# Wavelet stage written into the cross-attention's engine programs, the first batch's preparation between its chunks

## The chip, the cores and the metric

One core of a Trainium2 chip runs the whole layer in one launch. The metric is the device time in microseconds. The core has five engines with a program each: PE (matrix multiply), DVE (vector), ACT (activation), POOL (general) and SP (here only a queue of transfers). Each works through its own instructions in order, and they meet at semaphores. PE's clock has two granted levels in this trace, 1.0 (2.4 GHz) and 0.5 (1.2 GHz).

## What is computed

A decoder layer in three parts on x (16 batches of 256 rows, 128 wide). The change concerns the first and the opening of the second:

```python
x = layernorm(x + attn(x))        # 8 chunks of 512 rows, Haar wavelets, 3 levels
#   q, v = x @ W_q.T + b_q, x @ W_v.T + b_v
#   cq, cv = wavedec(q), wavedec(v);  mix = idwt(cq * cv * weights)
#   attn = mix @ W_out.T + b_out
x = layernorm(x + xattn(x, ctx, fside, mask))   # 16 heads, 1601 keys, per batch
#   logits = q k / sqrt(8) + (1 - mask) * -1e9;  p = softmax(logits) * fside
x = layernorm(x + ffn(x))         # 15 experts, top 3, and a shared one
```

## The kernel before

The program has three passes, one after the other: `wavelet_pass`, `cross_pass`, `experts_pass`. Each opens a scope of its own with its own SBUF buffers, PSUM banks, semaphores and a `Block`; at the end of a Block all five engines meet at a barrier before the next begins. The last pass is the same in both kernels.

**Wavelet pass** (lines 74 to 327). Eight chunks of 512 rows. Per chunk c: PE turns x (`turn`, L172), ACT copies it (L221), PE projects it to q and v (`project`, L189 and L190, 512 columns each), ACT copies both with their biases (L227, L229), DVE does 16 small wavelet operations (`wavelet`, L268 to L296), PE multiplies by W_out, adds bias and x (`finish`, L197 to L199: four tiles of three f32 products), and DVE normalises (`normalize`, L303 to L315) with a square root on ACT between (`root`, L233). POOL stores x1 to DRAM (L161). PE's order is turn(c+2), finish(c), project(c+2); DVE's is wavelet(c+1), normalize(c). `finish` writes one of two PSUM banks, `ps_o[u]`, so finish(c+1) doesn't wait for normalize(c). The loop over chunks is a hardware loop (`Fori`) over pairs.

**Cross pass.** A main loop over 16 batches, 4 head groups and 13 key tiles is laid out by hand as one table of slots; the work that prepares batch b+1 stands in slots of batch b. The first batch has no batch before it, so a `prologue` on each engine prepares it: keys and values are built from the context (`ctx0` to `ctx3`, `k0` to `k3`, `v0` to `v3`), the query from x1 (`x1`, `q`), the mask is turned to bf16 (`fill`), counted (`count`, `total`, `row`), the side input `fside` is turned (`f0` to `f4`). SP then places the three bf16 parts of q and k in the operands `q_aug` and `k_aug` by many small transfers (L627, L633, L640). Their constant rows are set by POOL and DVE (L740, L1059). Then come 16 sweeps of head group 0 (PE L1135 and L1136, DVE's maximum L967), `top0`, and 8 sweeps of group 1 (`EARLY`). After that the first scores (L1152) open the main loop. `PREPARE` is the order of the prologue. The four PSUM banks of `ps_r` are dealt out by a small planner from that order.

Of the kernel before, what the change touches and what calls it, by code (L numbers as in the profile page):

```python
# [3 lines left out]

# [67 lines left out]
def wavelet_pass(nc, x, W_qkv, b_qkv, W_out, b_out, weight_q, weight_v, x1_dram):  # L72
    B, L, D = x.shape
    H, M, Dh = weight_q.shape
    chunks = B * L // CH
    S = 0.5 ** 0.5
    x_t = x.rearrange("b l d -> (b l) d").rearrange("(c t p) d -> c p t d", t=TT, p=P)
    x1_t = x1_dram.rearrange("(c t p) d -> c p t d", t=TT, p=P)

    with Scope(nc, "wav") as s:  # L80
        ident = s.sb("ident", [P, P])
        w_nat = s.sb("w_nat", [P, 3, P])
        w_T = s.sb("w_T", [P, 3, P])
        wqv_rows = s.sb("wqv_rows", [M, 2, P])
        wqv_c = s.sb("wqv_c", [P, 2 * M])
        w_c = s.sb("w_c", [P, M])
        coef = s.sb("coef", [P, M])
        bias_q = s.sb("bias_q", [P, 1])
        bias_v = s.sb("bias_v", [P, 1])
        bias_o = s.sb("bias_o", [1, P])  # L90
        ones = s.sb("ones", [1, P])
        xin = [s.sb(f"xin{u}", [P, TT, P]) for u in range(2)]
        xT = [s.sb(f"xT{u}", [P, CH]) for u in range(2)]
        qv = [s.sb(f"qv{u}", [P, 2, CH]) for u in range(2)]
        a1 = s.sb("a1", [P, 2, CH // 2])
        d1 = s.sb("d1", [P, 2, CH // 2])
        a2 = s.sb("a2", [P, 2, CH // 4])
        d2 = s.sb("d2", [P, 2, CH // 4])
        a3 = s.sb("a3", [P, 2, CH // 8])
        d3 = s.sb("d3", [P, 2, CH // 8])  # L100
        p0 = s.sb("p0", [P, CH // 8])
        p1 = s.sb("p1", [P, CH // 8])
        p2 = s.sb("p2", [P, CH // 4])
        p3 = s.sb("p3", [P, CH // 2])
        r1 = s.sb("r1", [P, CH // 4])
        r2 = s.sb("r2", [P, CH // 2])
        mixed = [s.sb(f"mixed{u}", [P, CH]) for u in range(2)]
        stats = s.sb("stats", [P, TT, 6])
        mv = s.sb("mv", [P, TT, 2])
        std = s.sb("std", [P, TT])  # L110
        rstd = s.sb("rstd", [P, TT])
        eps = s.sb("eps", [P, 1])
        x1 = [s.sb(f"x1{u}", [P, TT, P]) for u in range(2)]
# [135 lines left out]
        def _(dve):  # L249
# [76 lines left out]
            normalize(chunks - 1, 1)  # L326

# [1423 lines left out]
```

## Time and profile before

| | |
|---|---|
| median of 3 runs | 2224.04 us (2214.43 to 2225.07) |
| the profiled execution: its own time | 2217.75 us |
| its span, first to last instruction | 2216.2 us |
| PE busy | 2012.0 us (91%) |
| DVE busy | 1728.3 us (78%) |
| ACT, POOL busy | 1399.2 us (63%), 1515.6 us (68%) |
| first matmul of the main loop (L1152) starts | 194.55 us |
| mean granted PE clock | 0.959 |

A busy time says how long an engine's instructions ran, not what the end waited for. What matters for this change lies in the first 194.55 us; the timeline and the table of stretches of that part are read below. A matmul in f32 shows as two records; where neighbouring rows of one kind are merged, the second number is the time from the first start to the last end.

### The profile page before, as it was taken

What the parts mean: (1) busy time and instruction counts of PE and PEld (TensorE: products, weight loads), DVE (VectorE), ACT (ScalarE), POOL (GpSimd) and SP (SyncE); (2) the same over time, 40 slices, a digit from 0 to 9 for tenths busy, and PEclk for the clock granted to TensorE, in tenths of its full rate; (3) what the DMA queues carried; (4) which work ended last, traced back from release to release, by engine and by line L of the source; (5) the groups of instructions that cost most, each with busy time, mean ns of one, the idle gap of its engine ahead of it and who ended that gap; (6) DMA issues with size and microseconds to landing.
All of it is one profiled execution on the core that took longest, in us unless ns stands there. A gap on an engine that the chain in (4) does not pass through costs nothing. (4 is left out here: it accounts for less than half of the span.)

```text
span 2216.2 us, 44218 instructions
## 1 busy us (share of the span) xinstructions
PE 2012.0 (91%) x15930; PEld 791.8 (36%) x15930; DVE 1728.3 (78%) x3045; ACT 1399.2 (63%) x2578; POOL 1515.6 (68%) x724
## 2 busy tenths in 40 slices
PE   7569999999999999999999999999999999599998
PEld 4332332323233333323232333232333232167776
DVE  6536878787878787978787878787878888288886
ACT  3123777777677777676767676767676766444443
POOL 0213989898889797979798988888888889500000
PEclk8656999999999999999999999999999999899999
DMA  1222323232323232323232323232323220200000
GB/s 56 78 68 73 86 62 88 73 77 71 80 70 81 67 82 66 82 67 80 68 80 68 80 70 77 70 80 70 81 82 70 76 56 7 58 15 10 19 9 10
DMA packets 108656, 142.05 MB, mean 64 GB/s; under 512 B 19064, under 2 KB 84906, under 8 KB 108458
## 3 DMA queue, kind: packets, MB, share of 16 engines
q1 hardware_dynamic: 84020, 76.01, 14.4%
q10 hardware_dynamic: 23158, 59.19, 9.0%
q0 software_dynamic: 1280, 4.20, 0.5%
q8 instruction: 126, 2.06, 0.4%
q14 instruction: 72, 0.59, 0.1%
HBM read 76.75 MB, written 6.29 MB: 37 GB/s over the span
## 5 line engine op out<-in xcount | busy, mean ns | idle before, releaser
L780 POOL TENSOR_TENSOR x_weights<-x_weights,x_gate_T 128x1024 f32<-128x1024 f32 x576 | 1350.9, 2371 | 301.6 <-ACT x_weights L917 301.0
L967 DVE TENSOR_REDUCE x_top<-x_ps_r 128x2 f32<-128x800 f32 (+1 forms) x1024 | 994.7, 988 | 318.1 <-PE x_ps_r L1136 308.0
L917 ACT ACTIVATE x_weights<-x_ps_s 128x512 f32<-128x512 f32 x1664 | 903.7, 596 | 429.9 <-PE x_ps_s L1152 421.0
L1169 PE MATMUL x_ps_o<-x_weights,x_values 128*32 128x512 f32 x6656 | 887.0, 605 | 22.1 <-ACT x_o_sb L875 21.8
L1136 PE MATMUL x_ps_r<-x_k_aug,x_q_aug 57*128 57x400 bf16 (+1 forms) x2048 | 362.8, 339 | 4.8 <-DMA x_k_aug<-x_row_bf 3.4
L1152 PE MATMUL x_ps_s<-x_q_aug,x_k_aug 60*128 60x256 bf16 x3328 | 326.0, 274 | 23.9 <-ACT x_weights L917 10.1
L1106 DVE TENSOR_TENSOR x_weights<-x_weights,x_ps_g 128x1024 f32<-128x1024 f32 x256 | 309.8, 1210 | 16.6 <-ACT x_weights L917 16.6
L1152 PEld LDWEIGHTS x_ps_s<-x_q_aug,x_k_aug 60*128 60x128 bf16 x3328 | 110.4, 95 | 592.7 <-ACT x_weights L917 429.1
L1169 PEld LDWEIGHTS x_ps_o<-x_weights,x_values 128*32 128x32 f32 x6656 | 133.1, 108 | 209.8 <-issue 134.6
L1445 POOL DMA_DIRECT2D out_dram<-moe_res x8 | 6.1, 758 | 286.2 <-DVE moe_res L1666 286.2
L1136 PEld LDWEIGHTS x_ps_r<-x_k_aug,x_q_aug 57*128 57x128 bf16 x2048 | 102.4, 94 | 205.1 <-DVE x_top L967 113.0
L1520 ACT ACTIVATE moe_hT<-moe_ps_h,moe_b 128x512 f32<-128x512 f32 x128 | 87.7, 685 | 137.2 <-PE moe_ps_h L1453 137.2
L1680 DVE SCALAR_TENSOR_TENSOR moe_acc<-moe_ps_y,moe_cw,moe_acc 128x128 f32<-128x128 f32 x480 | 134.4, 342 | 33.0 <-PE moe_ps_y L1461 30.1
L1461 PEld LDWEIGHTS moe_ps_y<-moe_w,moe_hT 128*128 128x128 f32 x960 | 128.6, 196 | 67.9 <-issue 54.9
L1453 PE MATMUL moe_ps_h<-moe_x2T,moe_w 128*128 128x512 f32 x256 | 136.8, 618 | 0.0
L1461 PE MATMUL moe_ps_y<-moe_w,moe_hT 128*128 128x128 f32 x960 | 130.0, 279 | 5.7 <-ACT moe_hT L1520 3.1
L819 ACT ACTIVATE x_gate_T<-x_ps_r 128x512 f32<-128x512 f32 x96 | 57.9, 603 | 48.2 <-PE x_ps_r L1208 48.2
L1208 PE MATMUL x_ps_r<-x_ident,x_nat 128*128 128x128 f32 (+1 forms) x416 | 72.7, 297 | 7.4 <-DVE x_top L967 7.4
L885 ACT ACTIVATE x_ps_g<-x_gate_T 128x512 f32<-128x512 f32 x128 | 77.8, 608 | 0.0
L1217 PE MATMUL x_ps_r<-x_ctx_T,x_w_sb 128*128 128x416 f32 x128 | 61.4, 566 | 12.2 <-DVE x_top L967 12.2
L161 POOL DMA_DIRECT2D x_dram<-wav_x x8 | 6.2, 771 | 87.4 <-DVE wav_x L315 87.4
L1223 PE MATMUL x_ps_r<-x_wv_sb,x_ctx_T 128*128 128x128 f32 x416 | 64.2, 295 | 0.0
(186 smaller groups left out, 1546.6 us busy)
## 6 DMA issues: line engine op xcount, KB each, us to landing
x_k_aug<-x_k_part SPq DMA_DIRECT2D x896, 52.0 KB
x_nat<-in_mask_BxSxS_ik_dram ACTq DMA_DIRECT2D x16, 1601.0 KB, 8.9
x_nat<-in_fside_BxSxS_dram ACTq DMA_DIRECT2D x16, 1601.0 KB, 9.4
x_ctx_nat<-in_ctx_dram SPq DMA_DIRECT2D x16, 768.0 KB
x_q_aug<-x_q_part SPq DMA_DIRECT2D x224, 32.0 KB
x_q_aug<-x_top_part SPq DMA_DIRECT2D x192, 2.0 KB
wav_xin<-in_x_dram SPq DMA_DIRECT2D x8, 256.0 KB, 2.9
x_dram<-wav_x POOLq DMA_DIRECT2D x8, 256.0 KB, 2.5
```

What stands on the lines that cost most here:

```text
L780: pool.tensor_tensor(w[:, :, 0:SQ], w[:, :, SQ:], gate_T[:, t, :].unsqueeze(1).to_broadcast([P, HG, SQ]), ALU.mult)\
L885: act.activation(ps_g[:, :, :], gate_T[:, lo:hi + 1:hi - lo, :], ACT.Copy).then_inc(gate_shown, 1)
L917: act.activation(w[:, 2 * e:2 * e + 2, SQ:], ps_s[e][:, :].rearrange("p (h q) -> p h q", h=2), ACT.Exp).then_inc(exp_ready, 1)
L967: dve.tensor_reduce(top4[:, :, :].rearrange("p (e i) h -> p e i h", e=2)[:, :, j * QT + qt, part], bank_pair(m)[:, :, 0:PART[part]], AX_X, ...
L1106: dve.tensor_tensor(w[:, :, 0:SQ], w[:, :, SQ:], ps_g[:, MINE.index(t - 1) % 2, :].unsqueeze(1).to_broadcast([P, HG, SQ]), ALU.mult)\
L1136: pe.matmul(ps_m[:, e, 0:n], q_aug[u][rows, NP * g + j, qt * P:(qt + 1) * P], k_aug[rows, NP * g + j, lo:lo + n], start=not add_mask, stop ...
L1152: last = pe.matmul(dst, k_aug[rows, NP * g + j, tile], q_aug[u][rows, NP * g + j, :], start=not general_way, stop=True)
L1169: last = pe.matmul(ps_o[32 * j:32 * j + 32, :], values[u][:, t, (DH + 1) * h:(DH + 1) * h + 32], ring(u, g, t)[:, place, :], start=(t == 0 ...
L1453: pe.matmul(ps_h[e % 2][:, :], w1[:, e, :], x2T[u][:, :], start=True, stop=True).then_inc(h_ready, 1)
L1461: last = pe.matmul(dst[:, tile], hT[e % 2][:, tile], w2[:, e, :], start=True, stop=e < E)
L1520: act.activation(hT[e % 2][:, :], ps_h[e % 2][:, :], ACT.Relu, bias=b1[:, e:e + 1]).then_inc(h_copied, 1)
L1680: last = dve.scalar_tensor_tensor(out=acc[u][:, t, :], in0=ps_y[e % 2][:, t * P:(t + 1) * P], scalar=cw[u][:, t, e:e + 1], in1=acc[u][:, t ...
```

## The change

`wavelet_pass` is gone as a pass. Its work stands in the prologues of `cross_pass` as `turn_x`, `project` and `finish` on PE, `project`, `root` and `store_x1` on ACT, `wavelet` and `normalize` on DVE, unrolled over the eight chunks, in the same order per chunk as before. A new table, `CHUNK_JOBS`, puts pieces of the first batch's preparation behind each chunk; ints are sweeps of head group 0. There is one Block for both, so the barrier between them goes.

The buffers of the wavelet stage are carved out of the attention's ring `weights` (made one tensor, `arena`). In PSUM it uses banks of the attention: `ps_s[0]` for turned x, `ps_s[1]` and `ps_g` for q and v, and for `finish` the one bank `ps_o`. So `finish(c)` now waits on `x1_ready` of the chunk before. x1 is stored from ACT's queue. The constant rows of `k_aug` and `q_aug` are placed by six transfers (`place_ones`) instead of POOL's and DVE's memsets. The context, the mask and the cross weights are loaded at the very start.

The table, and the buffers shared with the attention:

```diff
-PREPARE = FRONT[:10] + ["count", "total", "row"] + [f"v{k}" for k in range(4)] + [f"f{k}" for k in range(5)] + ["top0"]
+CHUNK_JOBS = (("ctx0", "ctx1", "ctx2", "ctx3"),
+              ("bias", "x1", "q", "k0", "k1"),
+              ("k2", "k3"),
+              ("count", "total", "row", "v0", "v1"),
+              ("v2", "v3", "f0"),
+              (0, 1, 2, 3, "f1"),
+              (4, 5, 6, 7, 8, "f2", "f3"),
+              (9, 10, 11, 12, 13, 14, 15, "f4"))
...
+        arena = s.sb("weights", [P, RING, HG, 2 * SQ])
+        weights = [arena[:, r, :, :] for r in range(RING)]
+        wav_x, wav_q, wav_v = ps_s[0], ps_s[1], ps_g[:, :, :].rearrange("p t q -> p (t q)")
```

In SP's program:

```diff
+            for c in range(2):
+                sp.dma_start(xin[c][:, :, :], x_c[c]).then_inc(xin_loaded[c], 16)
+            def place_ones():
+                for e in range(2):
+                    at = HALF_ROWS * e + MASKED
+                    sp.dma_start(k_aug[at + 1:at + 4, :, :], ones_row.unsqueeze(1).to_broadcast([3, H // 2, PK])).then_inc(ones_placed, 16)
+                    for u in range(2):
+                        sp.dma_start(q_aug[u][at:at + 1, :, :], ones_row[0:1, 0:SQ].unsqueeze(1).to_broadcast([1, H // 2, SQ]))\
+                          .then_inc(ones_placed, 16)
             def prologue():
-                load_ctx(0)
                 sp.wait_ge(made, 6)
-                sp.wait_ge(set_dve, N_SET)
+                place_ones()
+                load_x1_q(0)
```

In POOL's:

```diff
-            for e in range(2):
-                pool.memset(k_aug[HALF_ROWS * e + 32:HALF_ROWS * e + 64, :, :].bitcast(F32), TWO_ONES).then_inc(made, 1)
+            pool.memset(ones_row.bitcast(F32), TWO_ONES).then_inc(made, 1)
```

In ACT's:

```diff
+            def project(c):
+                u = c % 2
+                act.wait_ge(xT_ready, c + 1)
+                if c >= 2:
+                    act.wait_ge(wav_ready, c - 1)
+                act.activation(xT[u], wav_x[:, :], ACT.Copy).then_inc(xT_copied, 1)
+                if c + 2 < CHUNKS:
+                    load_x(c + 2)
+                act.wait_ge(qv_ready, c * 2 + 1)
+                act.activation(qv[u][:, 0, :], wav_q[:, :], ACT.Identity, bias=bias_q).then_inc(qv_copied, 1)
+                act.wait_ge(qv_ready, c * 2 + 2)
+                act.activation(qv[u][:, 1, :], wav_v, ACT.Identity, bias=bias_v).then_inc(qv_copied, 1)
...
+                for c, jobs in enumerate(CHUNK_JOBS):
+                    if c + 2 < CHUNKS:
+                        project(c + 2)
+                    root(c)
+                    for name in jobs:
+                        if name == "q":
+                            act.wait_ge(b_ready, 2)
+                        if name == "k2":
+                            cut_q(0)
+                        if name == "row":
+                            cut_k(0, 1)
+                        if name in FRONT:
+                            copy_job(front_prepared[name], name, 0, 0)
+                        if name == "k3":
+                            for piece in range(4):
+                                fill(0, 0, piece)
+                            next_gate(0)
+                            cut_k(0, 0)
+                    store_x1(c)
```

In DVE's:

```diff
+                wavelet(0)
+                for c, jobs in enumerate(CHUNK_JOBS):
+                    if c + 1 < CHUNKS:
+                        wavelet(c + 1)
+                    normalize(c)
+                    if c == 0:
+                        permute()
+                    for name in jobs:
+                        if isinstance(name, int):
+                            sweep(0, 0, 0, name)
...
+                join(0, 0)
+                split(side_prepared["top0"], 0)
                 for k in range(C.EARLY):
                     sweep(0, 1, 0, k)
```

In PE's:

```diff
+            def finish(c):
+                u = c % 2
+                pe.wait_ge(mixed_ready, c + 1)
+                if c:
+                    pe.wait_ge(x1_ready, c)
+                for t in range(TT):
+                    tile = slice(t * P, (t + 1) * P)
+                    pe.matmul(ps_o[:, tile], mixed[u][:, tile], wav_wT[:, 2, :], start=True, stop=False)
+                    pe.matmul(ps_o[:, tile], ones[0:1, :], bias_o, start=False, stop=False)
+                    last = pe.matmul(ps_o[:, tile], xT[u][:, tile], ident[:, :], start=False, stop=True)
+                last.then_inc(wav_ready, 1)
...
+                for c, jobs in enumerate(CHUNK_JOBS):
+                    if c + 2 < CHUNKS:
+                        turn_x(c + 2)
+                    finish(c)
+                    if c + 2 < CHUNKS:
+                        project(c + 2)
+                    for name in jobs:
...
+                        if isinstance(name, int):
+                            sweep(0, 0, 0, name, True)
+                        else:
+                            job(side_prepared[name] if name in SIDE else front_prepared[name], name, 0, 0)
+                job(side_prepared["top0"], "top0", 0, 0, 0)
                 for k in range(C.EARLY):
                     sweep(0, 1, 0, k, True)
```

How the order of PE's instructions moves is seen at two places. First, where a chunk ends and the next begins. Before, in the loop body of the wavelet pass (L189, L190 project, L172 turns the next x, L197 to L199 are `finish`, writing bank `ps_o`):

```order
L189 MATMUL wav_ps_q<-wav_xT,wav_w_T 128x512 [waits wav_qv_copied]
L190 MATMUL wav_ps_v<-wav_xT,wav_w_T 128x512
L168 ISA
L172 MATMUL wav_ps_x<-wav_ident,wav_xin 128x128 [waits wav_xT_copied,wav_x_loaded1]
L172 MATMUL wav_ps_x<-wav_ident,wav_xin 128x128 x3
L197 MATMUL wav_ps_o<-wav_w_T,wav_mixed 128x128 [waits wav_mixed_ready]
L198 MATMUL wav_ps_o<-wav_bias_o,wav_ones 128x128
```

Now, from chunk 1 to chunk 2 (L1177 and L1178 project, L1134 is `bias`, L1128 `x1`, L1136 `q`, L1130 `k0` and `k1`, L1170 turns x, L1187 opens `finish(2)`):

```order
L1177 MATMUL x_ps_s<-x_weights 128x512 [waits x_qv_copied,x_xT_copied]
L1178 MATMUL x_ps_g<-x_weights 128x512
L1134 MATMUL x_ps_r<-x_ones,x_b_perm 128x1 [waits x_f_read,x_set_dve]
L1134 MATMUL x_ps_r<-x_ones,x_b_perm 128x1
L1128 MATMUL x_ps_r<-x_ident,x_x_q 128x128 [waits x_f_read,x_x1q_loaded]
L1128 MATMUL x_ps_r<-x_ident,x_x_q 128x128
L1136 MATMUL x_ps_r<-x_x_T,x_w_sb 128x256 [waits x_f_read]
L1130 MATMUL x_ps_r<-x_ctx_T,x_w_sb 128x416 [waits x_f_read]
L1130 MATMUL x_ps_r<-x_ctx_T,x_w_sb 128x416 [waits x_d_read,x_f_read]
L1170 MATMUL x_ps_s<-x_ident,x_weights 128x128 [waits x_xT_copied,x_xin_loaded0]
L1170 MATMUL x_ps_s<-x_ident,x_weights 128x128 x3
L1187 MATMUL x_ps_o<-x_weights 128x128 [waits x_x1_ready,x_mixed_ready]
```

The preparation's matmuls stand in front of the next chunk's turn and `finish`, and `finish` has a second thing to wait for, `x_x1_ready`.

Second, where sweeps meet the wavelet chunks. Before, the fourth sweep of group 0 is followed by `f0` and the next sweeps:

```order
L1135 MATMUL x_ps_r<-x_neg,x_ident_bf 128x401 [waits x_m_read]
L1136 MATMUL x_ps_r<-x_k_aug,x_q_aug 128x401
L1135 MATMUL x_ps_r<-x_neg,x_ident_bf 128x401
L1136 MATMUL x_ps_r<-x_k_aug,x_q_aug 128x401
L1208 MATMUL x_ps_r<-x_ident,x_nat 128x128 [waits x_m_read,x_neg_made,x_gate_loaded]
L1208 MATMUL x_ps_r<-x_ident,x_nat 128x128 x3
L1135 MATMUL x_ps_r<-x_neg,x_ident_bf 128x400 [waits x_m_read]
```

Now the fourth sweep is followed by `f1` (L1121) and then by `finish(6)`:

```order
L1046 MATMUL x_ps_r<-x_neg,x_ident_bf 128x401 [waits x_m_read]
L1047 MATMUL x_ps_r<-x_k_aug,x_q_aug 128x401
L1046 MATMUL x_ps_r<-x_neg,x_ident_bf 128x401
L1047 MATMUL x_ps_r<-x_k_aug,x_q_aug 128x401
L1121 MATMUL x_ps_r<-x_ident,x_nat 128x128 [waits x_m_read]
L1121 MATMUL x_ps_r<-x_ident,x_nat 128x128 x3
L1187 MATMUL x_ps_o<-x_weights 128x128 [waits x_x1_ready,x_mixed_ready]
L1188 MATMUL x_ps_o<-x_weights,x_ones 128x128
```

Nine of the sixteen sweeps of group 0 now stand ahead of the last two `finish` in PE's queue, seven behind; each still waits for DVE to have read its banks (`x_m_read`).

## Rows read from the trace of the kernel before

**Rows 1.** Stretches: us; PE, PEld, DVE, ACT, POOL busy (x); granted clock, DMA share, GB/s.
```profile
0.00:12.75 12.75, 6.79 (x17) 3.56 (x17) 0.92 (x5) 3.25 (x4) 0.88 (x8) 1.00 0.29 78
12.75:94.00 81.25, 67.25 (x244) 43.95 (x244) 61.73 (x232) 23.77 (x35) 5.42 (x7) 0.75 0.11 39
94.00:100.94 6.94, 0.00 (x0) 0.03 (x1) 0.00 (x0) 0.00 (x0) 3.10 (x7) 0.50 0.31 92
100.94:111.87 10.93, 0.66 (x2) 0.29 (x3) 3.05 (x8) 0.38 (x1) 9.84 (x2) 0.50 0.82 239
111.87:133.24 21.37, 14.73 (x82) 12.15 (x82) 10.70 (x21) 12.18 (x22) 8.30 (x6) 0.69 0.31 98
133.24:145.96 12.72, 0.00 (x1) 0.03 (x1) 0.70 (x2) 0.00 (x0) 0.00 (x0) 0.58 0.33 73
145.96:194.55 48.59, 47.90 (x117) 13.61 (x118) 24.15 (x28) 2.99 (x5) 0.00 (x0) 0.50 0.19 47
```

**Rows 2.** Timeline, DVE, ends of chunks; start us, us, line, op; releaser.
```profile
31.83 1.37 DVE L315 TENSOR_SCALAR wav_x<-wav_ps_o,wav_mv,wav_rstd 128x128 f32<-128x128 f32 x4
...
58.12 1.36 DVE L315 TENSOR_SCALAR wav_x<-wav_ps_o,wav_mv,wav_rstd 128x128 f32<-128x128 f32 x4
...
64.62 0.89 DVE L303 BATCH_NORM_STATS2 wav_stats<-wav_ps_o 128x6 f32<-128x128 f32 x4
...
66.62 1.36 DVE L315 TENSOR_SCALAR wav_x<-wav_ps_o,wav_mv,wav_rstd 128x128 f32<-128x128 f32 x4
...
76.26 1.36 DVE L315 TENSOR_SCALAR wav_x<-wav_ps_o,wav_mv,wav_rstd 128x128 f32<-128x128 f32 x4
```

**Rows 3.** Timeline, PE: projections and closing matmuls at both clock levels.
```profile
29.74 0.39 PE L197 MATMUL wav_ps_o<-wav_w_T,wav_mixed 128*128 128x128 f32 x2
...
33.63 0.49 PE L199 MATMUL wav_ps_o<-wav_ident,wav_xT 128*128 128x128 f32 x2
...
61.34 1.12 PE L189 MATMUL wav_ps_q<-wav_xT,wav_w_T 128*128 128x512 f32 x2 [0.77 <-ACT wav_xT L221]
...
62.30 1.02 PE L190 MATMUL wav_ps_v<-wav_xT,wav_w_T 128*128 128x512 f32 x2
...
71.33 2.07 PE L189 MATMUL wav_ps_q<-wav_xT,wav_w_T 128*128 128x512 f32 x2 [0.83 <-ACT wav_xT L221]
...
73.19 1.91 PE L190 MATMUL wav_ps_v<-wav_xT,wav_w_T 128*128 128x512 f32 x2
...
74.90 0.63 PE L197 MATMUL wav_ps_o<-wav_w_T,wav_mixed 128*128 128x128 f32 x2
...
81.81 0.80 PE L199 MATMUL wav_ps_o<-wav_ident,wav_xT 128*128 128x128 f32 x2
```

**Rows 4.** Timeline, ACT: table load, copies of a chunk.
```profile
30.00 1.28 ACT L233 ACT_TABLE_LOAD   x1
...
60.61 0.60 ACT L221 ACTIVATE wav_xT<-wav_ps_x 128x512 f32<-128x512 f32 x1 [1.37 <-PE wav_ps_o L199]
...
75.15 0.69 ACT L229 ACTIVATE wav_qv<-wav_ps_v,wav_bias_v 128x512 f32<-128x512 f32 x1 [1.02 <-PE wav_ps_v L190]
```

**Rows 5.** Timeline, preparation: DVE, PE and the SP queue.
```profile
108.68 2.30 DVE L1046 COPY x_b_perm<-x_y 1x128 f32<-1x128 f32 x1 [14.68 <-DMA x_wo_sb<-in_L_xattn_wo_k_dram]
...
116.47 3.93 PE L1217 MATMUL x_ps_r<-x_ctx_T,x_w_sb 128*128 128x416 f32 x8
...
144.66 9.96 SPq L627 DMA_DIRECT2D x_k_aug<-x_k_part  x14
...
145.96 0.49 PE L1135 MATMUL x_ps_r<-x_neg,x_ident_bf 128*128 128x400 bf16 x1 [12.72 <-DMA x_k_aug<-x_row_bf]
...
147.82 0.99 DVE L967 TENSOR_REDUCE x_top<-x_ps_r 128x2 f32<-128x800 f32 x1 [13.88 <-PE x_ps_r L1136]
...
149.61 0.99 DVE L967 TENSOR_REDUCE x_top<-x_ps_r 128x2 f32<-128x800 f32 x1 [0.79 <-PE x_ps_r L1136]
...
178.08 0.99 DVE L967 TENSOR_REDUCE x_top<-x_ps_r 128x2 f32<-128x802 f32 x1 [0.80 <-PE x_ps_r L1136]
```

More of the change, by code:

```diff
@@ L5 @@
+import math
 from contextlib import ExitStack
@@ L383, in side_jobs, with cross_pass @@
     return jobs
-FRONT = ["x1", "q", "ctx0", "ctx1", "ctx2", "ctx3"] + [f"k{k}" for k in range(4)] + ["row"] + [f"f{k}" for k in range(5)]
-SIDE = ["count", "total"] + [f"v{k}" for k in range(4)] + ["top0"]
-PREPARE = FRONT[:10] + ["count", "total", "row"] + [f"v{k}" for k in range(4)] + [f"f{k}" for k in range(5)] + ["top0"]
-def cross_pass(nc, ctx, gate, mask, wq, bq, wk, bk, wv, bv, wo, bo, x1_dram, y2_dram):
+CHUNK_JOBS = (("ctx0", "ctx1", "ctx2", "ctx3"),
[6 more added lines that the diff above has]
+              (9, 10, 11, 12, 13, 14, 15, "f4"))
+ASIDE = ("bias", "count", "total", "v0", "v1", "v2", "v3", "top0")
+PREPARE = [name for jobs in CHUNK_JOBS for name in jobs if name in ASIDE or not isinstance(name, int)] + ["top0"]
+FRONT = [name for name in PREPARE if name not in ASIDE]
+SIDE = [name for name in PREPARE if name in ASIDE]
+def cross_pass(nc, x, W_qkv, b_qkv, W_out, b_out, weight_q, weight_v, ctx, gate, mask, wq, bq, wk, bk, wv, bv, wo, bo, x1_dram, y2_dram):
     C = CrossShapes
@@ L451, in cross_pass @@
         q_f = x1_T
-        weights = [s.sb(f"weights{r}", [P, HG, 2 * SQ]) for r in range(RING)]
+        arena = s.sb("weights", [P, RING, HG, 2 * SQ])
+        weights = [arena[:, r, :, :] for r in range(RING)]
         top4 = s.sb("top4", [P, HG * QT, 4])
@@ L907, in cycle @@
+                for u in range(2):
+                    act.wait_ge(x1_stored[u], 16 * (CHUNKS // 2))
             def cycle(b, u, is_first, is_last):
@@ L1173, in job @@
             def job(J, name, b, u, c=None):
-                aside = name[0] == "v" or name[:3] in ("top", "sum") or name in ("count", "total", "out")
+                aside = name[0] == "v" or name[:3] in ("top", "sum") or name in ("bias", "count", "total", "out")
                 kind = "d" if aside else "f"
@@ L1218, in job @@
                                      start=True, stop=True)
+                elif name == "bias":
+                    for n in range(2):
+                        last = pe.matmul(ps[:, n:n + 1], b_perm[:, n, :], ones[0:1, 0:1], start=True, stop=True)
                 elif name == "q":
@@ L1249, in prologue @@
             def prologue():
                 pe.sem_inc(applied, RING)
[L1251 to L1266 removed]
+                pe.wait_ge(made, 2)
@@ new lines, in prologue @@
+                turn_x(0)
+                pe.wait_ge(wav_loaded, 16 * 8)
+                for k in range(3):
+                    pe.transpose(ps_o[:, k * P:(k + 1) * P], wav_w[:, k, :], ident[:, :])
+                for k in range(2):
+                    last = pe.transpose(ps_o[:, 3 * P + k * WM:3 * P + (k + 1) * WM], wqv_rows[:, k, :], ident[0:WM, 0:WM])
+                last.then_inc(wT_ready, 1)
+                pe.wait_ge(wT_copied, 1)
+                project(0)
+                turn_x(1)
```

469 lines of the change are left out of this document (171 added, 298 removed).

## The prediction

> **What bounds the kernel now.** I read the busy times first, then the table of stretches of the opening, then the timeline of one wavelet chunk, then the preparation. Over the whole span PE is busy 91%, but this change touches only what comes before the first scores, which start at 194.55. From there on both programs issue the same instructions in the same order, so I take the main loop and the experts as unchanged, and the question is when the first scores start.
>
> The stretches [rows 1] show four kinds of time. 12.75 to 94.00 is the wavelet pass: 81.25 us with PE busy 67.25 and DVE 61.73, at a mean clock of 0.75. 94.00 to 111.87 is almost empty: 17.87 us in which PE works 0.66 (the barrier, loads, memsets). 111.87 to 133.24 is the preparation proper, 14.73 us of PE work. 133.24 to 145.96 is empty again: PE waits for the operands that SP places (12.72 idle before the first sweep [rows 5]). 145.96 to 194.55 are the 24 sweeps, PE busy 47.90 of 48.59, at clock 0.50. So some 30 us are plain waits that could be covered, and 21 us of preparation could hide under the wavelet chunks.
>
> **One chunk before.** DVE sets the pace at full clock: from the end of one normalisation to the start of the next takes 64.62 - (58.12 + 1.36) = 5.14 (16 wavelet operations), from there to the end of x1 3.36, together 8.50. At half clock a chunk took 9.64 (66.62 to 76.26) [rows 2]. It could run so tightly because `finish` of the next chunk wrote the other PSUM bank.
>
> **One chunk after.** There is one bank, so `finish(c)` starts when x1 of chunk c-1 is done. Behind it hangs a chain: `finish`, ACT's copy of turned x for chunk c+2 (it overwrites what `finish` reads), projection, ACT's copies, and only then, in ACT's order, `root(c)`, which DVE's normalisation needs. From rows: `finish` takes 29.74 to 34.12 = 4.4 at full clock, 74.90 to 82.61 = 7.7 at half; the projection 61.34 to 63.32 = 2.0, and 71.33 to 75.10 = 3.8 [rows 3]; the copy 0.60, and from the start of the last copy (75.15) over root to the end of x1 (77.62) 2.5 [rows 2, 4]. With four hand-overs of 0.1 a chunk costs 4.4 + 0.6 + 2.0 + 2.5 + 0.4 = **9.9 at full clock**, 7.7 + 0.6 + 3.8 + 2.5 + 0.4 = **15.0 at half**. DVE's 5.14 fits beside `finish`. So the chunks get slower, by 1.4 or 5.4 each; that is the price of the change.
>
> **The jobs in between.** After the projection PE is free 2.6 us before x1 is done; the jobs and the next turn (0.6, or 1.0 at half clock) that don't fit delay the next `finish`, since PE's queue is in order. The preparation's 14.73 us of PE work at clock 0.69 [rows 1] cannot all fit. Chunk 0: `permute` on DVE, 2.3 [rows 5], stands before the next wavelet: 2.3 + 5.14 + 3.36 + 0.2 = 11.0, so +1.1; at half clock PE's 13 turns are the later, estimated +2.5. Chunk 1: `x1`, ACT, `q`, `k0`, `k1` (1.0 per k [rows 5]) and the turn, 4.8 or 7.2, less 2.6: +2.2 or +4.6. Chunk 2: two k and a turn on PE, and 8 us of copies on ACT ahead of the next turned x: +1.0 or +2.0. Chunk 3: `total` needs DVE's `count`, which stands behind the normalisation, so count, row, v0, v1 and the turn all follow x1: +4.0 or +5.6. Chunk 4: 0 or +1.3. Five periods: 49.5 + 8.3 = 57.8 at full clock, 75.0 + 16.0 = 91.0 at half. These additions are estimates; their ends are 0 (all hides) and twice the values.
>
> **The opening.** x1 of chunk 0 was done at 31.83 + 1.37 = 33.2 [rows 2]. The same instructions stand there, but the mask and the context are now loading beside the first x and weights. No row shows that contention; ends 0 and 4 (DMA share was 0.29 then and 0.82 in the loading stretch [rows 1]), taken 1.5: 34.7.
>
> **The end of the prologue.** Sweeps come at the spacing of DVE's maxima, 149.61 - 147.82 = 1.79 at half clock; at full clock DVE's 0.99 is the floor [rows 5] and I take 1.2. Chunk 5 to 6, half clock: two sweeps are done before x1, two after it (1.0 + 2 x 1.79), `f1` 1.1 (four turns, estimated from the turn of x), `finish` 7.7, normalisation 3.5, and 1.0 as the first two are late: 17.9. At full clock the first sweep waits for its operands: the last 14 transfers at 9.96 / 14 = 0.71 each [rows 5], 10.0 in all, follow `cut_k` and land 1.3 later, 0.8 after x1 of chunk 5; then 4 sweeps, wavelet(7), normalisation: 15.2. Chunk 6 to 7: 1.0 + 3 x 1.79 + 2.2 + 7.7 + 3.5 = 19.8; at full clock 13.7. After the last x1: 1.0 + 5 x 1.79 + 1.0 = 10.9 to the last maximum of group 0, and from there as before 194.55 - 179.07 = 15.5; at full clock 8.0 + 11.3. Together **64.1 at half clock, 48.2 at full**.
>
> **The clock** decides between the columns. In the wavelet pass the mean was 0.75, half of the time at each level [rows 1], while the level fell after PE had stood idle and came back around projections; during the sweeps PE was busy 47.90 of 48.59 and the clock stayed at 0.50 to the end [rows 1]. I take half and half for the chunks, (57.8 + 91.0) / 2 = 74.4, and half clock for the end. The Trainium skill, "TensorE: Matmul & The Clock Gate", Part 1, says that sustained PE activity releases the throttle; by that rule the sweeps would run at full clock, the end would cost 48.2 instead of 64.1, and the gain would be 37; that is the full-clock rival below. The trace's own sweeps contradict it.
>
> **The sum.** First scores at 34.7 + 74.4 + 64.1 = 173.2, against 194.55: 21.4 us earlier. Against the profiled execution's own 2217.75 (span 2216.2) that is 2196.4. The median of the runs shown lies 6.3 above the profiled one, and the runs spread over 10.6, so I say **2197**.
>
> What else moves and costs nothing: x1's stores go from POOL to ACT's queue, but `normalize(c)` needs only the store of chunk c-2, two chunks old. POOL's memsets (most of its 9.84 busy in the loading stretch [rows 1]) and DVE's become six transfers at the start, where SP is free. The mask and the side input are used by my count more than 10 us after they land. If that cover went, PE would stand at `count` or `f0`, and the next `finish` behind it.
>
> **The rivals.**
> *Full clock.* If the added matmuls close PE's gaps, the clock may stay high. Chunks alone: 34.7 + 57.8 + 64.1 = 156.6, gain 38; the end too: 140.7, gain 53.9. For it: in the preparation, where 512- and 416-wide f32 products follow each other, the mean rose to 0.69 from 0.50. Against it: PE still waits for x1 in every chunk, and the sweeps' 0.50 [rows 1].
> *Half clock throughout.* 34.7 + 91.0 + 64.1 = 189.8, gain 4.8: no measurable change. For it: the last projection before, at 71.33, ran at half clock and so did the `finish` behind it [rows 3]. Against: the mean of 0.75 before.
> *Slower: the placing of k_aug is late.* Sweep 0 stands in PE's queue ahead of `finish(6)`, which did not depend on SP before. At half clock the operands must land 12.4 us after x1 of chunk 4; I work out 10.7. Every us beyond goes straight on the path. To end 0.5% slower from 189.8 they would have to land 17.6 later than that; at 20 later the scores start at 208, 2231 in all. For it: SP's queue carries all 32 placing transfers while the side input (the same 16 engines) loads. Against: before, the DMA share in the placing stretch was 0.33 [rows 1].
> *It doesn't do what it says:* if engines' orders interlock so that each job simply adds to the chunks, preparation's 21.37 stays on the path and only the empty stretches go, while chunks lengthen: 17.9 + 12.7 less 7 x 3.4 = 7 us gained, no measurable change.
>
> **How the numbers follow.** About 0.5% (11 us) is what a measurement of this kernel can tell. Forecast, gain 12 to 35: 0.60. Full clock, gain 35 to 57: 0.22. Half clock throughout: 0.12. Doesn't do what it says: 0.03. Slower: 0.03. Faster 0.82, same 0.15, slower 0.03. The range reaches to most of the full-clock case (gain 46) and into the half-clock case (gain 6): 2172 to 2212.
>
> **What would show it.** In the new profile: first scores at 173 (156 to 188); x1 of successive chunks 10 to 20 us apart, not 8.5; DVE waiting in each chunk for `root`, and PE's `finish` starting right after DVE's x1 (releaser DVE, or no wait where jobs are late); no idle stretch of 10 us; sweeps at 1.79 spacing with clock 0.50. The main loop's length from first scores to the end should be 2216.2 - 194.55 = 2021.7 within 3 us. It is wrong if that length changes, if the first sweep waits long for k_aug, or if chunks stay at 9 us.

## The result, and the profile after

The changed kernel takes **2190.65 us** (median of 4 runs, 2189.64 to 2198.72), the kernel before 2224.56 in the same measurement (4 runs, 2214.43 to 2227.94): a ratio of 0.9863, 95% interval 0.9823 to 0.9902, so 22 to 39 us or so are gained. The forecast was 2197 (2172 to 2212) and "faster". The profiled execution took 2190.65 itself, with a span of 2189.0; its stretches, cut where the first x1 is done, just behind the point where the clock falls in the sweeps, at the first scores and at the experts' first matmul (columns as in [rows 1]):

```profile
0.00:12.00 12.00, 2.29 (x9) 1.50 (x9) 4.41 (x6) 1.88 (x2) 1.87 (x11) 1.00 0.84 256
12.00:38.11 26.11, 20.50 (x61) 12.55 (x61) 13.70 (x51) 8.37 (x14) 0.00 (x0) 0.74 0.22 57
38.11:103.00 64.89, 55.16 (x244) 35.10 (x244) 49.65 (x168) 21.99 (x40) 10.84 (x6) 0.83 0.35 93
103.00:161.15 58.15, 56.08 (x150) 22.99 (x149) 32.27 (x68) 2.98 (x6) 0.00 (x0) 0.50 0.14 39
161.15:1891.64 1730.49, 1605.61 (x13998) 524.75 (x13997) 1395.98 (x1934) 1233.56 (x2325) 1481.75 (x687) 0.99 0.28 72
1891.64:2189.00 297.36, 271.09 (x1473) 194.15 (x1473) 231.33 (x816) 123.19 (x186) 6.18 (x8) 0.94 0.06 19
```

The kernel before, cut at the same two places behind the opening:

```profile
194.55:1925.58 1731.03, 1605.83 (x13997) 524.74 (x13996) 1396.01 (x1934) 1233.75 (x2325) 1482.04 (x687) 0.99 0.28 71
1925.58:2216.20 290.62, 268.84 (x1473) 193.44 (x1473) 231.09 (x816) 122.84 (x186) 6.06 (x8) 0.95 0.06 20
```

Three readings. The first scores start at 161.15 instead of 194.55, 33.4 earlier: of the empty stretches of [rows 1] nothing is left, and the same 24 sweeps and chunks now lie in one stretch in which PE is busy 134 of 161 us. The main loop is the same within 0.6 (1730.49 against 1731.03). The experts' part, in which not one instruction was changed, takes **6.7 us longer** (297.36 against 290.62). That is a fifth of the gain, given back 1700 us later.

The timeline of VectorE shows where. Before the loop's second pass, and again before its third:

```profile
2007.38 0.22 DVE L1602 SCALAR_TENSOR_TENSOR moe_cw<-moe_rank,moe_prob 128x60 f32<-128x60 f32 x1
2010.56 0.61 DVE L1636 SCALAR_TENSOR_TENSOR moe_acc<-moe_ps_y,moe_cw,moe_acc 128x128 f32<-128x128 f32 x2 [2.96 <-issue]
2012.69 0.61 DVE L1636 SCALAR_TENSOR_TENSOR moe_acc<-moe_ps_y,moe_cw,moe_acc 128x128 f32<-128x128 f32 x2 [1.52 <-issue]
...
2081.70 0.61 DVE L1636 SCALAR_TENSOR_TENSOR moe_acc<-moe_ps_y,moe_cw,moe_acc 128x128 f32<-128x128 f32 x2 [3.17 <-issue]
2083.82 0.61 DVE L1636 SCALAR_TENSOR_TENSOR moe_acc<-moe_ps_y,moe_cw,moe_acc 128x128 f32<-128x128 f32 x2 [1.51 <-issue]
```

"issue" with nothing named: the profile shows no engine and no transfer that VectorE waited for. Four such stretches, 9.2 us together; the kernel before has none. Two DMA queues are marked as carrying instructions. One of them, q8, has 6 packets in the experts' part of both kernels; the other differs. After, and before:

```profile
q14 instruction: 17, 0.14, 0.1%
```

```profile
q14 instruction: 6, 0.05, 0.0%
```

The additional packets lie where VectorE stands still. In the 10 us around the first stretch (2006 to 2016), and as many around the third (2077 to 2087), the changed kernel has three each; the kernel before has none at the same place of its loop (2040 to 2050). The first of these:

```profile
q14 instruction: 3, 0.02, 0.9%
```

In the opening, PE and DVE of the changed kernel show the mechanism that was forecast: `finish` starts when x1 of the chunk before is done, the projection waits for ACT's copy, and the first sweep stands right behind it.

```profile
88.90 1.36 DVE L930 TENSOR_SCALAR x_weights<-x_ps_o,x_weights 128x128 f32<-128x128 f32 x4
...
96.21 0.89 DVE L917 BATCH_NORM_STATS2 x_weights<-x_ps_o 128x6 f32<-128x128 f32 x4 [0.16 <-DVE x_weights L909]
98.76 1.37 DVE L930 TENSOR_SCALAR x_weights<-x_ps_o,x_weights 128x128 f32<-128x128 f32 x4
```

```profile
90.41 0.46 PE L1187 MATMUL x_ps_o<-x_weights 128*128 128x128 f32 x2 [0.68 <-DVE x_weights L930]
...
95.61 1.13 PE L1177 MATMUL x_ps_s<-x_weights 128*128 128x512 f32 x2 [0.75 <-ACT x_weights L688]
...
97.44 0.33 PE L1046 MATMUL x_ps_r<-x_neg,x_ident_bf 128*128 128x400 bf16 x1
...
101.08 0.51 PE L1046 MATMUL x_ps_r<-x_neg,x_ident_bf 128*128 128x400 bf16 x1 [1.40 <-DVE x_top L802]
```

The ends of x1 are at 38.11, 52.19, 63.31, 75.78, 90.26, 100.13, 116.66 and 135.84. Note the last PE rows: the same matmul takes 0.33 at 97.44 and 0.51 at 101.08, behind a wait of 1.40 for the maxima; in this execution the clock stays at its half level from there to the first scores.

### The profile page after: what moved, and what is told of

Read it like the earlier page. It is cut to its first block and busy times, and to the rows that moved or that the text cites. A ratio compares the mean times of both kernels' runs of the same rounds, so it can differ in the third digit from the quotient of the medians.

```text
span 2189.0 us, 44024 instructions
## 1 busy us (share of the span) xinstructions
PE 2010.7 (92%) x15930; PEld 791.0 (36%) x15930; DVE 1727.3 (79%) x3041; ACT 1392.0 (64%) x2573; POOL 1500.6 (69%) x712
## 3 DMA queue, kind: packets, MB, share of 16 engines
q8 instruction: 127, 2.08, 0.4%
## 5 line engine op out<-in xcount | busy, mean ns | idle before, releaser
L1121 PE MATMUL x_ps_r<-x_ident,x_nat 128*128 128x128 f32 (+1 forms) x416 | 72.2, 295 | 7.4 <-DVE x_top L802 7.4
L612 ACT ACTIVATE x_gate_T<-x_ps_r 128x512 f32<-128x512 f32 x96 | 57.9, 603 | 29.9 <-PE x_ps_r L1121 29.9
L1130 PE MATMUL x_ps_r<-x_ctx_T,x_w_sb 128*128 128x416 f32 x128 | 60.9, 558 | 12.2 <-DVE x_top L802 12.2
L1139 PE MATMUL x_ps_r<-x_wv_sb,x_ctx_T 128*128 128x128 f32 x416 | 64.1, 295 | 0.0
L552 POOL TENSOR_TENSOR x_k_part<-x_k_f,x_k_part 128x832 bf16<-128x832 f32 x32 | 57.2, 1788 | 5.7 <-ACT x_k_part L651 5.7
```

## Experiments

Times are medians; everything about stretches and instants is from the one profiled execution of each run. A "period" is the time from the end of one chunk's x1 to the end of the next, and "the five periods" are those between the x1 of chunks 0 and 5. "Scores" is the start of the first scores, "experts' part" from the experts' first matmul to the end.

**1. The changed kernel once more**, to see what of the trace repeats. No edit.

> The changed kernel once more, to see what its profile repeats. In the first profile the scores start at 161.15 and the experts' pass takes 297.4 us from its first matmul instead of 290.6, with four idle stretches of DVE (9.2 us) that end without a releaser. If these belong to where the code now lies, they stand again at the same instructions and the pass takes 297 again; if they are chance, it takes 290 to 292 and they are gone or elsewhere.

2191.61 us (2187.35 to 2196.3), ratio 0.9882 (0.9854 to 0.991). The first x1 came at 32.86 instead of 38.11, scores at 156.78, and the four stretches of VectorE stand at the same four instructions (2.89, 1.50, 3.03, 1.63), the experts' part again at 297.0. So the loss belongs to the program, and the end of the first x1 varies from one execution to the next by some 5 us.

Two more things do not repeat, and they bear on everything said of the clock. The five periods took 66.1 us at a mean clock of 0.77, where the first profile had 62.0 at 0.83. And in the sweeps the clock came back once, during `finish(7)`, and fell again during the next long wait for the maxima:

```profile
120.00:122.00 2.00, 2.00 (x6) 0.63 (x6) 1.15 (x2) 0.00 (x0) 0.00 (x0) 0.50 0.00 0
...
124.00:126.00 2.00, 2.00 (x13) 1.63 (x12) 0.00 (x0) 0.35 (x1) 0.00 (x0) 1.00 0.41 131
```

```profile
129.54 0.34 PE L1046 MATMUL x_ps_r<-x_neg,x_ident_bf 128*128 128x400 bf16 x1
...
132.44 0.51 PE L1046 MATMUL x_ps_r<-x_neg,x_ident_bf 128*128 128x401 bf16 x1 [2.28 <-DVE x_top L802]
```

In the first profile the same instructions ran at 0.50 throughout. What the same program does with the clock therefore differs between executions, and a single profile settles only a large difference.

**2. All jobs behind the last chunk.** The merged program without the overlap: the preparation and also the sixteen sweeps of group 0 stand behind the last chunk.

```
-CHUNK_JOBS = (("ctx0", "ctx1", "ctx2", "ctx3"), ("bias", "x1", "q", "k0", "k1"), ...
+CHUNK_JOBS = ((), (), (), (), (), (), (), ("ctx0", ..., 0, 1, 2, 3, "f1", ..., 15, "f4"))
```

> All jobs stand behind the last chunk; one Block, the early loads and the six placing transfers stay. My theory: most of the gain comes from jobs and placing hidden under the chunks, and the one-bank chain costs 1.4 to 5.4 per chunk, so first scores at about 200 (last x1 near 118, 21 of preparation, 13 of placing, 48 of sweeps), total 2222 to 2232. Rival: the gain is the barrier and the loads, the interleaving gives nothing: first scores near 161 to 170, total near 2195.

2238.86 us (2236.58 to 2242.68), ratio **1.0094** (1.0066 to 1.0121): slower than the kernel before, and above the expected 2222 to 2232. Scores at 200.75, as expected, though the last x1 came at 127.95 instead of near 118. Up to the scores, in experiment 1 with the jobs between the chunks and here with the jobs behind:

```profile
0.00:156.78 156.78, 130.48 (x461) 69.44 (x463) 100.16 (x291) 35.41 (x62) 12.19 (x17) 0.74 0.30 82
```

```profile
0.00:200.75 200.75, 153.03 (x463) 82.38 (x463) 95.75 (x291) 35.30 (x62) 10.11 (x17) 0.63 0.23 64
```

The 44 us between them have two parts of equal size. PE stands idle 47.7 us instead of 26.3, which is 21.4 more, 13.8 of it behind the last x1, where the waits of the preparation (PE works 1.75 us from 132 to 140) and of the placing (4.0 us from 144 to 156) are in the open again. And the same matmuls are busy 153.03 instead of 130.48, which is 22.6 more, at a clock of 0.63 instead of 0.74. Against the first profile of the changed kernel it is 39.6 us, 20.6 idle and 19.0 busy. The periods show the second part: 15.0, 14.6, 15.0, 13.7 and 13.7 us at clocks of 0.53 to 0.63, *longer* than those of the changed kernel (14.1, 11.1, 12.5, 14.5, 9.9), which hold the jobs as well. The half-clock price of a bare chunk, 15.0, is what was forecast; that the chunks sit near it was not. One Block and early loads without the overlap do not pay for the one bank.

**3. ScalarE's root ahead of the next copies.** ACT did `root(c)` behind the copies of q and v of chunk c+2; here in front of them.

```
+                if c >= 2:
+                    root(c - 2)
                 act.wait_ge(qv_ready, c * 2 + 1)
...
                         project(c + 2)
-                    root(c)
+                    else:
+                        root(c)
```

> ACT does the square root of chunk c before the copies of q and v of chunk c+2. My theory: each chunk's chain is finish, turned x, projection, copies, root, x1; without projection and copies in it, a chunk is 3 to 5 us shorter where no job is in the way. First scores at 148 (143 to 154), total 10 to 18 below the changed kernel. Rival: PE's queue with its jobs sets the pace, not the wait for root: less than 3 us.

2183.74 us (2179.54 to 2185.28), ratio 0.9836 (0.9809 to 0.9864). x1 at 33.15, 42.97, 55.35, 66.09, 80.17, 89.5, ...: five periods in 56.4 us, scores at 150.00. The four profiles with the old order and the jobs in place (the two of the changed kernel and those of experiments 5 and 6) have 60.4 to 66.1, so this is more than their spread. The chain finish, copy, projection, copies, root, x1 did set the periods, as the prediction said, and part of it was an order on ACT and nothing else. In the time it is worth 8 us, less than the expected 10 to 18.

**4. The kernel before with one PSUM bank for `finish`.** The price of the change, alone. The semaphore `x1_ready` starts at one here, so the added wait is for the x1 of the chunk before.

```
-        ps_o = [s.ps(f"ps_o{u}", [P, CH]) for u in range(2)]
+        ps_o = [s.ps("ps_o0", [P, CH])] * 2
...
                 pe.wait_ge(mixed_ready, c + 1)
+                pe.wait_ge(x1_ready, c + 1)
```

> The kernel before, only its closing matmuls write one PSUM bank and wait for x1 of the chunk before. My theory: the chunk goes from 8.5 to 9.9 at full clock and from 9.6 to 15.0 at half, seven times: 10 to 38 us, about 20 slower than before (2244). Rival: the second bank gave nothing, DVE is the limit: within 3 us of before.

2260.51 us (2258.73 to 2261.82), ratio 1.0186 (1.016 to 1.0213). x1 ends at 33.54, 48.64, 63.57, 77.71, 93.94, 109.06, 120.1 and 131.83, scores at 232.56, 38.0 us later. The medians differ by 43, more than the expected 10 to 38 and twice the 20 that was named, since the periods are again those of half clock: the five take 75.5 us at a mean clock of 0.57, where the kernel before has 44.4 at 0.84. The two at 0.50 and 0.51 took 15.1 and 16.2. Without anything between the chunks, waiting for the bank costs twice, once as a wait and once through the clock.

**5, 6 and 9. Where the loop lies in VectorE's code.** 64, then 96 more instructions on VectorE in the last wait of the cross-attention, and 87 in the kernel *before*. Each writes one column of a new tile that nobody reads; the 64 take 1.20 us there, in a wait of 5.5.

```
+        pad = s.sb("pad", [P, 96])
...
+                for i in range(64):
+                    dve.memset(pad[:, i:i + 1], 0.0)
                 scale(SIDE_END, B * G - 1, G - 1)
```

> The changed kernel with 64 more instructions on VectorE (memsets of one column of an unused tile) in the last wait of the cross-attention, before the experts' code. In the changed kernel the experts' part takes 297.4 us against 290.6 before, and VectorE idles four times (2.96, 1.52, 3.17, 1.51 us) with nothing to wait for, at the first instructions of the loop body's second and third passes. Theory (where the loop body lies in VectorE's code decides whether it has to be loaded again at each pass): a shift of 64 instructions changes this: most likely the four stretches vanish, the instruction packets of queue 14 in the experts' part fall from 17 to about 6, the part takes 290 to 292 us, and the time falls by 5 to 8 us to 2183 to 2186 us; the shift may also fall short, then the stretches stay or change place. Rival (the idle stretches come from the experts' data or from the DMAs that run then): all as in the changed kernel, 297 us and 2190 to 2192 us.

> The same with 96 memsets instead of 64. Theory of the code's place: the number of idle stretches at the loop's start depends on the shift alone, so it may differ from that with 64 and from that with none; an experts' part of 290 to 292 us where they are gone, 297 where they are there. Rival: 297 us whatever the shift.

> The kernel BEFORE with 87 memsets on VectorE in the last wait of the cross-attention: as many instructions as the change puts ahead of the experts' loop on this engine (the loop begins at instruction 2252 before and at 2339 in the changed kernel). Theory of the code's place: the four idle stretches without a releaser appear in the kernel before as well, at the first instructions of the second and third pass of the loop, queue 14 carries 17 packets instead of 6 in the experts' part, and this part takes 297 us instead of 290.6; the time is that of before plus 6 to 7 us. Rival (something else in the changed layout, such as the merged program on the other engines, makes them): 290.6 us, 6 packets, none of the stretches.

| kernel | added on VectorE | idle without releaser | q14 packets, experts' part | experts' part, us |
|---|---|---|---|---|
| before | 0 | none | 6 | 290.6 |
| before, one bank (4) | 0 | none | 6 | 291.1 |
| before | 87 | 3.04, 3.16 | 17 | 293.3 |
| changed | 0 | 2.96, 1.52, 3.17, 1.51 | 17 | 297.4 |
| changed, runs 1, 2, 3, 7, 10 | 0 | four each, 1.5 to 3.1 | 17 | 296.3 to 299.1 |
| changed | 64 | none | 6 | 290.1 |
| changed | 96 | 2.99, 2.92 | 16 | 295.7 |

With 64, VectorE's timeline at the same place, and queue 14:

```profile
2012.56 0.22 DVE L1605 SCALAR_TENSOR_TENSOR moe_cw<-moe_rank,moe_prob 128x60 f32<-128x60 f32 x1
2014.43 1.13 DVE L1639 SCALAR_TENSOR_TENSOR moe_acc<-moe_ps_y,moe_cw,moe_acc 128x128 f32<-128x128 f32 x4 [1.65 <-PE moe_ps_y L1420]
```

```profile
q14 instruction: 6, 0.05, 0.1%
```

And the kernel before with 87:

```profile
2052.44 0.22 DVE L1649 SCALAR_TENSOR_TENSOR moe_cw<-moe_rank,moe_prob 128x60 f32<-128x60 f32 x1
2055.70 1.13 DVE L1683 SCALAR_TENSOR_TENSOR moe_acc<-moe_ps_y,moe_cw,moe_acc 128x128 f32<-128x128 f32 x4 [3.04 <-issue]
```

The same code with other instructions ahead of it: the stretches go at one shift, come back in part at another, and appear in the kernel that never had them. Wherever there are stretches there are 16 or 17 packets, and 6 where there are none; how many stretches there are, two or four, the packets do not tell. Together with the packets that land in the stretches themselves this says that instructions of the loop body are loaded again at its second and third pass, and that whether this happens depends on where the body lies. That queue 14 serves VectorE is concluded from this and not shown by itself. That 87 would give all four stretches and 297 us was wrong, it gave two and 293.3; what else counts in the layout stays open. The whole time with 64 is 2183.68 us (2177.07 to 2188.46), ratio 0.9827 (0.9796 to 0.9859), 7 to 8 below the two medians of the changed kernel; the intervals of the ratios overlap, so the gain rests on the experts' part. The single runs with 96 and with 87 took 2187.12 and 2231.86 us. The second is 14 us above the profiled 2217.75 of the kernel before where 6 to 7 were expected: its main loop took 1739.9 instead of 1731.0, the experts' part 2.7 more, and the scores came 2.6 later.

**7. Early root, and loads that are not needed yet behind the wavelet's weights.**

```
+            sp.wait_ge(wav_loaded, 16 * 8)
             sp.dma_start(ctx_nat[:, 0:KT - 1, :], ...
...
-                load_mask(0)
                 act.wait_ge(made, 3)
                 project(0)
+                load_mask(0)
```

> The changed kernel with ScalarE's root ahead of the next copies (as in the run with the early root) and with the mask's load and the context's and cross-attention weights' loads issued behind the wavelet weights' arrival. Theory (the first x1 waits for weights whose loads share the DMA engines with loads that are not needed yet; first x1 at 33.2 to 38.1 us in the changed kernel): the first x1 at 28 to 31 us instead of 33.15, the first scores at 143 to 148 us instead of 150.0, time 2 to 5 us under the 2183.7 us of the early root alone, so 2179 to 2182. Rival (the preparation's loads then land late and PE stands at ctx0 or at the mask): a new wait of PE for a DMA between 30 and 60 us, and no gain over 2183.7.

2180.69 us (2171.63 to 2182.35), ratio 0.9813 (0.9778 to 0.9849). The first PE row that needs the wavelet weights, in the changed kernel and here:

```profile
10.73 0.90 PE L1198 MATMUL x_ps_o<-x_ident,x_weights 128*128 128x128 f32 x3 [5.06 <-DMA x_weights<-in_L_attn_weight_v_dram]
```

```profile
6.36 0.90 PE L1202 MATMUL x_ps_o<-x_ident,x_weights 128*128 128x128 f32 x3 [0.77 <-DMA x_weights<-in_L_attn_weight_v_dram]
```

The weights' way past the other loads cost 4.4 us (3.9 against experiment 3, where this row starts at 10.29), and x1 of chunk 0 comes at 28.71; the five periods (57.9) hold no wait of PE for a transfer. Scores at 147.31, in the expected range. The two kernels' intervals overlap, so the gain over experiment 3 is seen in the trace rather than in the time.

**8. Early root, later loads and the 64 memsets together.**

> The changed kernel with the early root, the later loads and the 64 memsets on VectorE together. If the three act apart from each other: first x1 near 28.7 us and first scores at 147 us as with root and loads alone (2180.7 us), no idle stretch without a releaser in the experts' part and that part 290.5 us instead of 297, so 2173 to 2176 us, some 15 us under the changed kernel and 45 under the kernel before. Rival (the code's place has an effect of its own on the main loop, which the memsets may upset): experts' part 290 but the main loop longer than 1731 us by what was won, 2180 us.

**2176.35 us** (5 runs, 2169.02 to 2177.82), ratio **0.9801** (0.9779 to 0.9824), 41.6 below the kernel before in the same measurement and the lowest median here; it lies just above the expected 2173 to 2176. Scores at 144.65, no idle stretch without a releaser, experts' part 288.7. Part of what was won is lost as the rival said, in the main loop. Its profiled execution has a longer main loop, 1742.4; with the 87 memsets in the kernel before it was 1739.9, but with 64 and 96 in the changed kernel 1734.1 and 1731.1. The memsets stand behind this loop, so whether they have to do with it is not shown. In three eighths of it, 1010 to 1658, the granted clock averages 0.99 instead of 1.00 and ACT's longest wait for PE is 4.5 instead of 1.9: short dips, whose cause stays open.

**10. Useless work between the chunks.** Experiment 2 with eight transposes of the identity behind the projection of each of the first five chunks.

```
+                    if c < 5:
+                        pe.wait_ge(idle_work, c)
+                        for j in range(8):
+                            last = pe.transpose(ps_r[:, j // 4, j % 4 * P:(j % 4 + 1) * P], ident[:, :], ident[:, :])
+                        last.then_inc(idle_work, 1)
```

> The kernel with all jobs behind the last chunk, and eight useless transposes of the identity (128x128, float) on TensorE into a bank that nobody reads, behind the projection of each of the first five chunks. Without them the five periods between the x1 of chunks 0 and 5 took 72.0 us at granted clocks of 0.53 to 0.63. Theory (what kept the changed kernel's periods short is that its jobs fill TensorE's waits and the clock then stays at the full level): the clock of these stretches rises to 0.7 to 1.0 and the five periods take 56 to 66 us although there is more work. Rival (jobs only take place in gaps, the clock has other reasons): the clock stays at 0.5 to 0.6 and the periods grow by 1 to 2 us each, 77 to 82 us in all.

2222.05 us (one run) against 2238.86 in experiment 2, whose four runs start at 2236.58: **17 us faster with more work**. In the profiles 11.5 of it come before the scores, and 3.0 in parts that the edit doesn't touch. The same 72 us without and with the transposes:

```profile
33.00:105.00 72.00, 57.92 (x156) 35.62 (x156) 39.29 (x152) 10.78 (x20) 0.00 (x0) 0.57 0.10 31
```

```profile
33.00:105.00 72.00, 57.81 (x212) 38.45 (x212) 46.87 (x181) 11.08 (x21) 0.00 (x0) 0.72 0.11 35
```

PE's busy time is the same, since each matmul is shorter; the clock rises from 0.57 to 0.72, x1 of chunk 5 comes at 94.89 instead of 105.18, the five periods take 61.2 instead of 72.0, scores are at 189.23 instead of 200.75. The rival (77 to 82) falls.

**11. The same trick in the sweeps.** Experiment 8 with two transposes behind each of the first 24 sweeps.

```
+            def keep_busy():
+                for _ in range(2):
+                    n = len(extra)
+                    if n > 3:
+                        pe.wait_ge(idle_work, n - 3)
+                    pe.transpose(ps_s[0][:, n % 4 * P:(n % 4 + 1) * P], ident[:, :], ident[:, :]).then_inc(idle_work, 1)
+                    extra.append(n)
...
                             sweep(0, 0, 0, name, True)
+                            keep_busy()
```

> The best kernel so far (early root, later loads, 64 memsets) with two useless float transposes of the identity (128x128) on TensorE behind each of the first 24 sweeps, into a bank that is free then. Those sweeps run at the granted clock 0.50 although TensorE is busy 96% of that stretch (1.79 us each, mostly bf16 matmuls of 400 columns); from x1 of chunk 5 to the first scores it is 60.7 us. Theory (as with the wavelet's periods, the float matmuls are what the clock answers to, the bf16 sweeps are not): the granted clock of this stretch rises well above 0.5, a sweep with its two transposes takes 1.2 to 1.5 us, and the stretch 48 to 55 us; first scores 133 to 139 us instead of 144.65. Rival (more work at the same half clock): 0.5 us more for each sweep, 72 to 73 us for the stretch, first scores near 157 and the time 12 us above 2176.

One run, 2178.56 us (its main loop took 1733.0, 9 less than in the profile of experiment 8). Experiment 8 without and this one with them, two stretches each:

```profile
84.00:100.00 16.00, 15.15 (x45) 8.06 (x44) 11.30 (x33) 0.89 (x2) 0.00 (x0) 0.55 0.06 18
...
120.00:130.00 10.00, 9.70 (x24) 2.78 (x24) 5.78 (x7) 0.00 (x0) 0.00 (x0) 0.50 0.00 0
```

```profile
84.00:100.00 16.00, 14.15 (x67) 7.22 (x65) 13.91 (x46) 2.35 (x5) 0.00 (x0) 0.98 0.10 27
...
120.00:130.00 10.00, 10.00 (x28) 3.04 (x27) 5.57 (x8) 0.00 (x0) 0.00 (x0) 0.50 0.00 0
```

The clock held until about 99 here: the first six sweeps and `finish(6)` ran at the full level, against the first two and a half sweeps in experiment 8. It fell during a wait of 2.77 us for the maxima, and then it is 0.50 although PE is busy all of the time, 10.00 of 10.00 between 120 and 130. From x1 of chunk 5 to the scores it took 66.8 instead of 60.7, scores at 153.98: the rival holds at about half its price (12 us). The theory, that float matmuls lift the clock in the sweeps as they do between chunks, falls for the 54 us behind the wait, where two transposes per sweep did not bring it back. Whether they held it up before that wait, or this execution would have done so without them, one run does not tell. What holds the clock down in the sweeps stays open; experiment 1, where it came back once, shows that it is not the instructions alone.

## Why the prediction was right, and where it was not

Its sum against the profiled execution, which took 2190.65 where the sum said 2196.4:

| step | forecast | measured | once more (experiment 1) |
|---|---|---|---|
| x1 of chunk 0 | 34.7 | 38.1 | 32.9 |
| five periods | 74.4 | 62.0 | 66.1 |
| from x1 of chunk 5 to the first scores | 64.1 | 61.0 | 57.8 |
| first scores | 173.2 | 161.15 | 156.8 |
| first scores to the end | 2021.7 | 2027.85 | 2029.0 |

**The direction and the mechanism hold.** The empty stretches went, chunks got slower by the chain through one bank, and the jobs filled it. The price of a chunk is right at both levels: the period from x1 of chunk 4 to that of chunk 5, at clock 1.00, took 9.87 (9.9 forecast); the first three bare chunks of experiment 2, at 0.53 to 0.59, took 14.6 to 15.0 (15.0 forecast). None of the rivals with a wait came about: the first sweep follows the projection without a wait, k_aug is in place in time, PE has no idle stretch of 10 us, and the jobs do not simply add.

**The step that was mis-sized is the clock's mix in the five periods,** "I take half and half for the chunks". The granted clock from 38.11 to 100.13 averages 0.83 to 0.84 (the five periods' 0.64, 1.00, 0.73, 0.88, 1.00 by their lengths), so two thirds of the time at the full level. The prediction's own two columns, 57.8 and 91.0, give 65.7 when they are mixed so that two thirds of the time pass at the full level; so 8.7 of the 12.4 are the clock, and 3.7 are additions that were put too high. In experiment 1 the periods' clocks (0.58, 0.90, 0.73, 0.88, 0.73) average 0.77; the same reckoning gives 69.7, so of the 8.3 us there 4.7 are the clock and 3.6 the additions. The additions' error repeats, and the clock's depends on the execution. One addition can be read by itself: the period from chunk 1 to 2, at clock 1.00, took 11.1 where 9.9 + 2.2 = 12.1 were forecast. The level had been taken from the kernel before, as if it belonged to the place in the program; experiments 2 and 10 show that it depends on what PE has to do there. The full-clock rival named the reason rightly ("if the added matmuls close PE's gaps"). Its price for the chunks, 57.8, was nearer than the 74.4 of the sum; for the end, where the clock stayed at 0.50, it was not.

The rule of the Trainium skill's "TensorE: Matmul & The Clock Gate", Part 1, that sustained activity releases the throttle, is borne out between the chunks: 0.57 to 0.72 by added matmuls alone. In the sweeps the trace disagrees with it: PE busy 56.08 of 58.15, or 10.00 of 10.00 in experiment 11, at 0.50.

**The start** was taken at 1.5 of bounds 0 and 4; the weights came 4.6 later than before in this execution and 3.8 in experiment 1, with a DMA share of 0.84 in the first 12 us, and moving the loads took 4.4 back. So the contention itself was near its upper bound of 4. What it does to x1 of chunk 0 is decided by the clock, which the prediction left out here. Six profiles have these loads and ACT's old order: x1 came at 38.1, 38.2 and 37.3 where the clock had fallen to 0.50 or 0.52 between 24 and 28 us, and at 32.9, 33.2 and 33.7 where it still read 0.92 to 1.00. The 34.7 lies between two outcomes and met neither.

**The end of the prologue** was 3.1 shorter than forecast: 16.5, 19.2 and 25.3 for 17.9, 19.8 and 26.4. The sweeps' spacing of 1.79 came as said (VectorE's maxima at 121.29 and 123.08), and so did their clock of 0.50 in this profile, while in experiment 1 it rose for 6 us around `finish(7)`.

**Beyond the first scores** the prediction said "the experts as unchanged" and gave 2021.7 within 3 as its own test. The test failed by 6.2: -0.5 in the main loop, +6.7 in the experts. The instructions were indeed the same ones; their place in VectorE's code was not. No term of the sum was for that. The first scores came 12.0 earlier than forecast and the rest took 6.2 longer, so the two errors took each other back by half: that the total came within 6 us is in part luck.

## What to carry to other kernels

Where a PE-bound chain runs at half clock in waits, price it at both levels and ask what will fill the waits afterwards: here the preparation and sixteen sweeps among the chunks were worth 40 to 44 us up to the first scores, half of it as waits that were covered and half because the same matmuls ran shorter, and even useless matmuls bought 11.5. Look at more than one profile before a clock is put down to a cause. When a stage is merged into another program, look at what the loads at the start now share, and at the order on the side engines (ACT's root, 8 us). Compare the unchanged parts too: an idle stretch with no releaser at a loop's start, with more instruction packets beside it, says that code ahead of the loop has moved it, and some dummy instructions in a wait can put it back.

## What the hardware showed that was not expected

- Instructions of a VectorE loop are loaded once or again at later passes, depending on what lies ahead: 6 or 16 to 17 packets on queue 14 in the experts' part, stretches of 2.9 to 3.2 us (with a second of 1.5) at the start of the second and the third pass, 0 to 9.2 us in all.
- More work on PE made a stretch faster: clock 0.57 to 0.72, periods 14.4 to 12.2 us on average.
- PE busy 10.00 of 10.00 us at a granted clock of 0.50, in sweeps of bf16 matmuls with 400 columns and float transposes between them, and 9.70 of 10.00 without these. In the changed kernel the same matmul took 0.33 before a wait of 1.40 us and 0.51 behind it, and remained so for 60 us. In another execution of the same program the clock came back within these 60 us for 6.
- At the start the recorded clock reads 1.00, yet the projection's first pair took 2.08 at 12.72 us, as at half clock in [rows 3], and 1.13 at 17.36; in experiment 1 it took 2.07 even at 17.29: the record of the first microseconds does not tell the level.
- The main loop, the same instructions in all kernels, took 1730.5 to 1742.4 us in the profiles of the thirteen runs; the changed kernel twice took 1730.5 and 1732.1. The cause stays open.
